# Routed experts: the inner rows are split in halves before they are transposed, and the transpose goes from TensorE to one DMA per tile; the first layer runs three tiles ahead; GpSimd's drains at the ends of blocks are left out

## The chip, the cores and the metric

The kernel runs as one program on one core of a Trainium2 chip. The metric is the device time of one execution in microseconds (us). The engines are PE (TensorE), DVE (VectorE), ACT (ScalarE), POOL (GpSimd) and SP (SyncE, which here only starts transfers); each runs its own instructions in order and waits on semaphores for the others.

## The reference

Two layers of cross attention, each followed by a mixture of experts, on 2 x 1024 rows of 256 values. Cut to the part that the change touches:

```python
def _expert_stack(x, W1, b1, W2, b2):
    h = jax.nn.gelu(jnp.einsum('btd,edf->ebtf', x, W1) + b1[:, None, None, :], approximate=False)
    return jnp.einsum('ebtf,efd->ebtd', h, W2) + b2[:, None, None, :]
...
x = x + jnp.tanh(g_xattn[0]) * _L0_xattn_ref(_layernorm(x), ctx, ...)
x = x + jnp.tanh(g_ffn[0]) * _L0_ffn_ref(_layernorm(x), ...)   # 15 experts, top 3, and 2 shared
x = x + jnp.tanh(g_xattn[1]) * _L1_xattn_ref(_layernorm(x), ctx, ...)
x = x + jnp.tanh(g_ffn[1]) * _L1_ffn_ref(_layernorm(x), ...)   # 8 experts, top 2
```

Each expert maps 256 values to 512 (first layer), applies GELU, and maps them back to 256 (second layer). A row goes only to its chosen experts.

## The kernel before

The program is a row of blocks: start, then for each of the two layers `attention`, `route` (which also computes the two shared experts of layer 0), `experts` and `combine`. A block ends with a meeting of all engines: each engine drains, signals, and goes on when all have signalled. Between the two layers `recycle_semaphores` (line 119) adds two more meetings.

`experts` (line 1013) is where the change is. The rows are sorted by expert into tiles of 128 rows, and each tile has one expert: 62 tiles in layer 0, 39 in layer 1. Values are carried as two float16 halves (high = the cast, low = the rest), so every product is three matmuls: high x high, high x low, low x high. Tile t passes through these steps, each in a function of its engine's block:

- POOL `gather` (line 779): the tile's rows by an indirect DMA into `xin`, four tiles ahead. PE `turn_x` (1081): 2 transposes into `ps_x`. ACT `columns_high` (1134) and DVE `columns_low` (1166): the halves `xh` and `xl`.
- PE `hidden` (1089): 6 matmuls of 512 columns into `ps_h`. DVE `bias_hidden` (1173): loads the tile's expert number into a register, adds the bias, writes `h_pre`. In layer 0 the bias row comes by a DMA of SP (1057), in layer 1 from a table. ACT `active` (1140): GELU, writes `h` (float32, rows by inner columns).
- PE `turn_h` (1099): 4 transposes of float32 into `ps_t`. ACT `hidden_high` (1146) and DVE `hidden_low` (1184): the halves `hh` and `hl` from `ps_t`, already transposed.
- PE `rows_out` (1107): 12 matmuls of 256 columns into `ps_y`. DVE `keep` (1191): adds the output bias, writes `y`. POOL (1069): an indirect DMA scatters the tile to `expert_rows_out`, which `combine` reads.

The order of each engine's work is written by hand in its loop. PE's goes, for each t, `hidden(t+2)`, `turn_h(t+1)`, `rows_out(t)`, `turn_x(t+4)`; DVE's goes `bias_hidden(t+2)`, `hidden_low(t+1)`, `keep(t)`, `columns_low(t+4)`:

```python
for t in range(-2, N):
    if t + 2 < N:
        bias_hidden(t + 2)
    if 0 <= t + 1 < N:
        hidden_low(t + 1)
    if t >= 0:
        keep(t)
    if t + 4 < N:
        columns_low(t + 4)
```

ACT's goes `hidden_high(t+1)`, `active(t+2)`, `columns_high(t+4)`. So on DVE and on ACT the work on `hidden_low` and `hidden_high` is that of the tile before the one whose bias and GELU stand beside it. All of `h`, `hh`, `hl`, `y`, `ps_x` and `ps_y` have two buffers; `ps_h`, `ps_t` and `h_pre` have one.

Of the kernel before, what the change touches and what calls it, by code (L numbers as in the profile page):

```python
# [31 lines left out]
P = 128  # L32
D = 256
# [74 lines left out]
class Build:  # L108
# [10 lines left out]
    def recycle_semaphores(self):  # L119

        self.nc.all_engine_barrier()
        self.nc.clear_and_free_semaphores(self.sems)
        self.nc.all_engine_barrier()
        self.sems = []
# [34 lines left out]
    def start(self):  # L159
        nc = self.nc  # L160
        self.tables(0)
        with ExitStack() as tmp:
# [7 lines left out]
            block = tmp.enter_context(nc.Block())  # L170
# [261 lines left out]
    def attention(self, L):  # L432
# [7 lines left out]
        with ExitStack() as tmp:  # L440
# [36 lines left out]
            block = tmp.enter_context(nc.Block())  # L477
# [23 lines left out]
            def _(pool):  # L501
                for n in steps:
# [21 lines left out]
                    if cfg["shared"] and inside(n - OUT):  # L524
                        c = n - OUT
                        pool.wait_ge(rows_ready, c + 1)
                        if c >= 1:
                            pool.wait_ge(base_step, 2 * c)
                        nc.gpsimd.tensor_scalar(based[:], rows_n[:, c % 2, :], self.tg[:, 2 * L + 1:2 * L + 2], None, ALU.mult).then_inc(base_step, 1)
                        pool.wait_ge(base_step, 2 * c + 1)  # L530
                        nc.gpsimd.tensor_tensor(self.x[:, c, :], self.x[:, c, :], based[:], ALU.add).then_inc(base_step, 1)

# [259 lines left out]
    def route(self, L):  # L792
# [11 lines left out]
        with ExitStack() as tmp:  # L804
# [44 lines left out]
            with nc.Block() as block:  # L849
# [6 lines left out]
                def _(pool):  # L856
# [12 lines left out]
                    for i in range(PARTS):  # L869
                        pool.wait_ge(q["hit"], i + 1)  # L870
                        nc.gpsimd.tensor_tensor(tile_hit[:, i % NB, :, 1, :], hit[:, i % NB], by_slot_tile(pair_no[:, i * PK:(i + 1) * PK]),
                                                ALU.mult).then_inc(q["tile_hit"], 1)
                    for a in range(XB):
                        self.first_gather(pool, a)
# [138 lines left out]
    def experts(self, L):  # L1013
# [4 lines left out]
        streamed = shared > 0  # L1018
        pre = f"l{L}_e_"
        sem = lambda name: self.sem(pre + name)  # L1020
        with ExitStack() as tmp:
# [5 lines left out]
            hh, hl = sb("hh", [P, 2, HC, P], F16), sb("hl", [P, 2, HC, P], F16)  # L1027
# [6 lines left out]
            ps_x, ps_h, ps_t, ps_y = psb("ps_x", [P, 2, 512]), psb("ps_h", [P, HID]), psb("ps_t", [P, HID]), psb("ps_y", [P, 2, 512])  # L1034
            x_turned, xh_ready, xl_ready = sem("x_turned"), sem("xh_ready"), sem("xl_ready")
            h_done, h_biased, h_ready = sem("h_done"), sem("h_biased"), sem("h_ready")
            h_turned, hh_ready, hl_ready = sem("h_turned"), sem("hh_ready"), sem("hl_ready")
# [4 lines left out]
            block = tmp.enter_context(nc.Block())  # L1042
# [7 lines left out]
            if streamed:  # L1050
                @block.sync
                def _(sp):
                    for t in range(N):
                        e = sp.value_load(self.eid[0:1, t:t + 1], min_val=shared, max_val=n_exp - 1)
                        if t >= BB:
                            sp.wait_ge(h_biased, t - BB + 1)
                        sp.dma_start(b1[:, t % BB, :], ins["biases0"][bass.ds(e, 1), 0:HID].broadcast_to([P, HID])).then_inc(b1_in[t % BB], 16)
# [17 lines left out]
            def _(pe):  # L1075
# [13 lines left out]
                def hidden(t):  # L1089
                    pe.wait_ge(xl_ready, t + 1)  # L1090
                    if t >= 1:
                        pe.wait_ge(h_biased, t)
                    for c in range(DC):
                        for part, w in ((xh, 0), (xh, 1), (xl, 0)):
                            mm = nc.tensor.matmul(ps_h[:], part[:, t % 2, c, :], weight(t, w, c * HID, HID),  # L1095
                                                  start=(c == 0 and part is xh and w == 0), stop=(c == DC - 1 and part is xl))
                    mm.then_inc(h_done, 1)

                def turn_h(t):
                    pe.wait_ge(h_ready, t + 1)  # L1100
                    if t >= 1:
                        pe.wait_ge(hl_ready, t)
                    for c in range(HC):
                        mm = nc.tensor.transpose(ps_t[:, c * P:(c + 1) * P], h[:, t % 2, c * P:(c + 1) * P], self.ident[:])  # L1104
                    mm.then_inc(h_turned, 1)

                def rows_out(t):
                    pe.wait_ge(hl_ready, t + 1)
                    if t >= 2:
                        pe.wait_ge(y_ready, t - 1)  # L1110
                    for c in range(HC):
                        for part, w in ((hh, 0), (hh, 1), (hl, 0)):
                            mm = nc.tensor.matmul(ps_y[:, t % 2, 0:D], part[:, t % 2, c, :], weight(t, w, DC * HID + c * D, D),  # L1113
                                                  start=(c == 0 and part is hh and w == 0), stop=(c == HC - 1 and part is hl))
                    mm.then_inc(y_done, 1)
# [4 lines left out]
                for t in range(-2, N):  # L1120
                    if t + 2 < N:
                        hidden(t + 2)
                    if t + 3 < N:
                        e_of[t + 3] = pe.value_load(self.eid[0:1, t + 3:t + 4], min_val=shared, max_val=n_exp - 1)
                    if 0 <= t + 1 < N:
                        turn_h(t + 1)
                    if t >= 0:
                        rows_out(t)
                    if t + 4 < N:
                        turn_x(t + 4)  # L1130

            @block.scalar
            def _(act):
# [20 lines left out]
                for t in range(-2, N):  # L1154
                    if 0 <= t + 1 < N:
                        hidden_high(t + 1)
                    if t + 2 < N:
                        active(t + 2)
                    if t + 4 < N:
                        columns_high(t + 4)  # L1160

            @block.vector
            def _(dve):
# [9 lines left out]
                def bias_hidden(t):  # L1173
# [6 lines left out]
                    nc.vector.scalar_tensor_tensor(out=h_pre[:], in0=ps_h[:], scalar=1.0 / WSCALE,  # L1180
# [23 lines left out]
                for t in range(-2, N):  # L1204
                    if t + 2 < N:
                        bias_hidden(t + 2)
                    if 0 <= t + 1 < N:
                        hidden_low(t + 1)
                    if t >= 0:
                        keep(t)  # L1210
                    if t + 4 < N:
                        columns_low(t + 4)
# [3 lines left out]
    def combine(self, L):  # L1216
# [8 lines left out]
        with ExitStack() as tmp:  # L1225
# [11 lines left out]
            block = tmp.enter_context(nc.Block())  # L1237
# [103 lines left out]
class Dense:  # L1341
# [117 lines left out]
    def pool(self, pool):  # L1459
        for i in range(self.n):  # L1460
# [105 lines left out]
```

## Time and profile before

| what | value |
|---|---|
| median of 3 runs | 862.18 us (860.6 to 865.44) |
| the profiled execution, its own time | 857.99 us |
| span of its trace | 856.0 us |
| TensorE clock granted, mean | 0.94 of full speed |
| PE busy | 739.5 us (86% of the span) |
| PE weight loads busy | 568.3 us (66%) |
| DVE busy | 569.0 us (66%) |
| ACT busy | 405.9 us (47%) |
| POOL busy | 388.3 us (45%) |
| DMA | 96.58 MB, mean 113 GB/s |
| routed experts, layer 0 and layer 1 | about 273 to 484 us, and 691 to 825 us of the span |

Busy time is the sum of an engine's instructions. The ends of matmuls are modelled, so starts of successive matmuls are the safer measure of PE's pace. The drains that end a block are instructions of an engine's queue (POOLq, DVEq) and not counted as busy; the view of a source line shows their start and duration, and that duration includes what the engine still had to finish. The profiled execution is 4.2 us under the median of the three.

### The profile page before, as it was taken

Reading aid. Unit: us, or ns where it says so; the run is one execution under the profiler, and the core shown is the slowest. Engines: PE = TensorE matmul, PEld = TensorE weight load, DVE = VectorE, ACT = ScalarE, POOL = GpSimd, SP = SyncE. Lnnn points to the kernel's source line nnn. Section 1 sums busy time; section 2 is a strip of 40 time slices with the busy share of each in tenths; the row PEclk is TensorE's granted clock in tenths of the full one; section 3 lists DMA queues with packets and bytes.
Section 4 is the critical chain, followed back from the end, with each engine's and each line's share of the span. In section 5 each row is a group of like instructions: output and inputs, shape, how many; then the busy total and the mean of one; then the engine's idle time right before and its main releaser. Section 6 shows DMA issues by size and latency. Waiting matters only on the chain. (4 is left out here: it accounts for less than half of the span.)

```text
span 856.0 us, 17196 instructions
## 1 busy us (share of the span) xinstructions
PE 739.5 (86%) x5328; PEld 568.3 (66%) x5328; DVE 569.0 (66%) x1191; ACT 405.9 (47%) x833; POOL 388.3 (45%) x419
## 2 busy tenths in 40 slices
PE   4699999699996999999999679599995169999947
PEld 2578888556664677777777457488884137777736
DVE  2668888799862666666666356299997836666633
ACT  2166666366662444444444423367773124444424
POOL 2525563545444456565655200444543235565520
PEclk9999999999998999999999888799998579999988
DMA  5102222142335555555555262123224112222209
GB/s 165 52 26 93 93 88 93 56 149 67 127 104 153 148 160 166 160 162 160 159 155 166 99 210 74 50 83 103 93 93 152 70 45 80 83 82 85 82 32 294
DMA packets 53344, 96.58 MB, mean 113 GB/s; under 512 B 9383, under 2 KB 32299, under 8 KB 53133
## 3 DMA queue, kind: packets, MB, share of 16 engines
q1 hardware_dynamic: 43564, 69.00, 26.5%
q0 software_dynamic: 9696, 26.49, 9.4%
q8 instruction: 50, 0.82, 0.4%
q14 instruction: 34, 0.27, 0.1%
HBM read 75.88 MB, written 19.58 MB: 112 GB/s over the span
## 5 line engine op out<-in xcount | busy, mean ns | idle before, releaser
L1069 POOL DMA_INDIRECT expert_rows_out<-l_e_y,dest_of_slot x101 | 99.7, 987 | 125.8 <-DVE l_e_y L1197 125.8
L1113 PE MATMUL l_e_ps_y<-weights,l_e_hh 128*128 x808 | 137.9, 273 | 0.4 <-DVE l_e_hl L1188 0.4
L1095 PE MATMUL l_e_ps_h<-weights,l_e_xh 128*128 x404 | 122.0, 384 | 3.3 <-DVE l_e_h_pre L1180 2.1
L1150 ACT CAST l_e_hh<-l_e_ps_t 128x512 f16<-128x512 f32 x101 | 59.2, 586 | 136.9 <-PE l_e_ps_t L1104 136.9
L781 POOL DMA_INDIRECT l_xin<-rows_normalised,row_of_slot x101 | 99.0, 981 | 48.1 <-issue 29.5
L1113 PE MATMUL l_e_ps_y<-weights,l_e_hl 128*128 x404 | 110.1, 273 | 0.0
L1188 DVE TENSOR_TENSOR l_e_hl<-l_e_ps_t,l_e_hh 128x512 f16<-128x512 f32 x101 | 69.9, 692 | 32.1 <-ACT l_e_hh L1150 32.0
L1113 PEld LDWEIGHTS l_e_ps_y<-weights,l_e_hh 128*128 128x128 f16 x808 | 79.0, 98 | 9.1 <-issue 0.9
L616 PE MATMUL l_ps_ta<-l_vals,weights 128*128 128x102 f32 (+1 forms) x640 | 78.0, 277 | 0.0
L1095 PE MATMUL l_e_ps_h<-weights,l_e_xl 128*128 x202 | 77.6, 384 | 0.0
L616 PEld LDWEIGHTS l_ps_ta<-l_vals,weights 128*128 128x128 f32 (+1 forms) x640 | 74.1, 192 | 0.2
L523 POOL TENSOR_TENSOR rstd<-rstd,neg_half 128x1 f32<-128x1 f32 x32 | 21.3, 666 | 112.7 <-DVE rstd L681 105.2
L1138 ACT CAST l_e_xh<-l_e_ps_x 128x256 f16<-128x256 f32 x101 | 37.6, 372 | 65.8 <-PE l_e_ps_x L1086 65.7
L1144 ACT ACTIVATE l_e_h<-l_e_h_pre 128x512 f32<-128x512 f32 x101 | 63.9, 632 | 7.9 <-DVE l_e_h_pre L1180 7.8
L1464 POOL TENSOR_TENSOR d_hl<-d_h,d_hh 128x512 f16<-128x512 f32 x32 | 44.0, 1376 | 43.7 <-ACT d_hh L1441 43.6
L1180 DVE SCALAR_TENSOR_TENSOR l_e_h_pre<-l_e_ps_h,l_e_b 128x512 f32<-128x512 f32 x62 | 42.9, 692 | 31.2 <-PE l_e_ps_h L1095 31.2
L1104 PEld LDWEIGHTS l_e_ps_t<-ident,l_e_h 128*128 128x128 f32 x404 | 50.3, 140 | 19.9 <-ACT l_e_h L1144 0.9
L708 DVE TENSOR_REDUCE l_smax<-l_ps_s 128x16 f32<-128x1232 f32 x32 | 45.8, 1431 | 25.2 <-PE l_ps_s L543 25.2
L1104 PE MATMUL l_e_ps_t<-ident,l_e_h 128*128 128x128 f32 x404 | 60.7, 273 | 0.4 <-DVE l_e_hl L1188 0.4
L1095 PEld LDWEIGHTS l_e_ps_h<-weights,l_e_xh 128*128 128x128 f16 x404 | 39.7, 98 | 31.2 <-issue 6.4
L1286 PE MATMUL l_c_ps_mix<-weights,l_c_diag 128*128 128x256 f32 x160 | 42.3, 433 | 20.7 <-DMA weights<-expert_rows_out 20.7
L1170 DVE TENSOR_TENSOR l_e_xl<-l_e_ps_x,l_e_xh 128x256 f16<-128x256 f32 x101 | 42.8, 425 | 25.6 <-ACT l_e_xh L1138 18.7
(206 smaller groups left out, 1550.6 us busy)
## 6 DMA issues: line engine op xcount, KB each, us to landing
weights<-in_weights SPq DMA_DIRECT2D x32, 512.0 KB, 3.9
l_e_b<-in_biases SPq DMA_DIRECT2D x62, 256.0 KB, 3.4
d_stage<-in_weights SPq DMA_DIRECT2D x18, 512.0 KB, 4.6
weights<-expert_rows_out SPq DMA_DIRECT2D x16, 384.0 KB, 5.4
rows_normalised<-l_rows_n SPq DMA_DIRECT2D x32, 128.0 KB, 1.7
weights<-expert_rows_out SPq DMA_DIRECT2D x16, 256.0 KB, 4.7
weights<-in_biases SPq DMA_DIRECT2D x1, 3072.0 KB, 11.2
x_all<-in_x SPq DMA_DIRECT2D x4, 512.0 KB, 7.1
```

Of the source, the lines that this page charges most:

```text
L616: mm = nc.tensor.matmul(ps_av[:, w0:w0 + VW, :].rearrange("p h e -> p (h e)"), probs_t[0:chunk_rows(c), c, :], vals[0:chunk_rows(c), n // ...
L708: nc.vector.tensor_reduce(smax[:, a % 2], scores, AX_X, ALU.max).then_inc(smax_done, 1)
L781: self.nc.gpsimd.indirect_dma_start(self.xin[:, a % XB, :], None, self.xd, bass.IndirectOffsetOnAxis(ap=self.row_of_slot[:, a:a + 1], axis ...
L1069: nc.gpsimd.indirect_dma_start(self.yg, bass.IndirectOffsetOnAxis(ap=self.dest_of_slot[:, c:c + 1], axis=0), y[:, c % 2, :], None).then_in ...
L1095: mm = nc.tensor.matmul(ps_h[:], part[:, t % 2, c, :], weight(t, w, c * HID, HID), start=(c == 0 and part is xh and w == 0), stop=(c == DC ...
L1104: mm = nc.tensor.transpose(ps_t[:, c * P:(c + 1) * P], h[:, t % 2, c * P:(c + 1) * P], self.ident[:])
L1113: mm = nc.tensor.matmul(ps_y[:, t % 2, 0:D], part[:, t % 2, c, :], weight(t, w, DC * HID + c * D, D), start=(c == 0 and part is hh and w = ...
L1144: nc.scalar.activation(h[:, t % 2, :], h_pre[:], ACT.Gelu).then_inc(h_ready, 1)
L1150: nc.scalar.copy(hh[:, t % 2].rearrange("p c t -> p (c t)"), ps_t[:]).then_inc(hh_ready, 1)
L1180: nc.vector.scalar_tensor_tensor(out=h_pre[:], in0=ps_h[:], scalar=1.0 / WSCALE, in1=b1[:, t % BB, :] if streamed else bias_row(e_of[t], 0 ...
L1188: nc.vector.tensor_tensor(hl[:, t % 2].rearrange("p c t -> p (c t)"), ps_t[:], hh[:, t % 2].rearrange("p c t -> p (c t)"), ALU.subtract).t ...
L1464: self.nc.gpsimd.tensor_tensor(self.hl[:, i % self.HB, :], self.h[:, i % 2, :], self.hh[:, i % self.HB, :], ALU.subtract).then_inc(self.hl ...
```

## The change

- `hidden_high` and `hidden_low` now read `h`, before any transpose, and write the two halves side by side into `h_parts` (128 rows x 1024 float16).
- `turn_h` leaves PE. SP starts one transposing DMA per tile, from `h_parts` (2 buffers) to `h_t` (3 buffers), both in SBUF: 256 KB a tile, 101 of them. `rows_out` reads `h_t`. In layer 0 the bias transfer of tile t+3 stands behind the transpose of tile t on SP.
- `ps_t` is gone and `ps_h` has two banks. PE's loop runs `hidden` three tiles ahead of `rows_out` (`LEAD`); DVE's and ACT's loops do the bias, the GELU and the halves of one tile in one turn.
- The drain of POOL at the end of all nine blocks is left out, with waits for POOL's last results put in its place, and the two meetings of `recycle_semaphores` signal without drains.

```diff
-        self.nc.all_engine_barrier()
+        self.nc.all_engine_barrier(sem_only=True)
...
-            block = tmp.enter_context(nc.Block())
+            block = tmp.enter_context(nc.Block(no_gpsimd_drain=True))
...
+                def turn_h(t):
+                    sp.wait_ge(hl_ready, t + 1)
+                    if t >= HT:
+                        sp.wait_ge(y_done, t - HT + 1)
+                    sp.dma_start_transpose(h_t[:, t % HT].rearrange("p w c t -> p (w c) t"),
+                                           h_parts[:, t % 2].rearrange("p w n -> p (w n)")).then_inc(h_turned[t % HT], 16)
...
+                for t in range(N):
+                    turn_h(t)
+                    if streamed and t + BB < N:
+                        bias_in(t + BB)
...
                 def rows_out(t):
-                    pe.wait_ge(hl_ready, t + 1)
+                    pe.wait_ge(h_turned[t % HT], 16 * (t // HT) + 16)
...
-                for t in range(-2, N):
-                    if t + 2 < N:
-                        hidden(t + 2)
+                for t in range(-LEAD, N):
+                    a = t + LEAD
+                    if a < N:
+                        hidden(a)
...
-                    if 0 <= t + 1 < N:
-                        turn_h(t + 1)
                     if t >= 0:
                         rows_out(t)
-                    if t + 4 < N:
-                        turn_x(t + 4)
+                    if a + 2 < N:
+                        turn_x(a + 2)
...
                 def hidden_high(t):
-                    act.wait_ge(h_turned, t + 1)
+                    act.wait_ge(h_ready, t + 1)
                     if t >= 2:
-                        act.wait_ge(y_done, t - 1)
-                    nc.scalar.copy(hh[:, t % 2].rearrange("p c t -> p (c t)"), ps_t[:]).then_inc(hh_ready, 1)
+                        act.wait_ge(h_turned[(t - 2) % HT], 16 * ((t - 2) // HT) + 16)
+                    nc.scalar.copy(h_parts[:, t % 2, 0, :], h[:, t % 2, :]).then_inc(hh_ready, 1)
...
+                for a in range(N):
+                    active(a)
+                    hidden_high(a)
+                    if a + 2 < N:
+                        columns_high(a + 2)
...
                 def hidden_low(t):
                     dve.wait_ge(hh_ready, t + 1)
-                    if t >= 2:
-                        dve.wait_ge(y_done, t - 1)
-                    nc.vector.tensor_tensor(hl[:, t % 2].rearrange("p c t -> p (c t)"), ps_t[:], hh[:, t % 2].rearrange("p c t -> p (c t)"),
+                    nc.vector.tensor_tensor(h_parts[:, t % 2, 1, :], h[:, t % 2, :], h_parts[:, t % 2, 0, :],
                                             ALU.subtract).then_inc(hl_ready, 1)
...
-                for t in range(-2, N):
-                    if t + 2 < N:
-                        bias_hidden(t + 2)
-                    if 0 <= t + 1 < N:
-                        hidden_low(t + 1)
-                    if t >= 0:
-                        keep(t)
-                    if t + 4 < N:
-                        columns_low(t + 4)
+                for t in range(-LEAD, N):
+                    a = t + LEAD
+                    if a < N:
+                        bias_hidden(a)
+                    if t >= 0:
+                        keep(t)
+                    if a < N:
+                        hidden_low(a)
+                    if a + 2 < N:
+                        columns_low(a + 2)
```

On DVE, one turn of the loop in the middle of layer 0's tiles, before (the names: `l_e_h_pre` is the row before GELU, `l_e_hl` the low half, `l_e_y` the tile's output, `l_e_xl` the low half of the input; TENSOR_LOAD and ISA bring the expert number into a register):

```order
L1170 TENSOR_TENSOR l_e_xl<-l_e_ps_x,l_e_xh 128x256
L1174 TENSOR_LOAD expert_of_tile
L1174 ISA x2
L1180 SCALAR_TENSOR_TENSOR l_e_h_pre<-l_e_ps_h,l_e_b 128x512
L1188 TENSOR_TENSOR l_e_hl<-l_e_ps_t,l_e_hh 128x512
L1197 ISA
L1197 SCALAR_TENSOR_TENSOR l_e_y<-l_e_ps_y,xt_all 128x256
L1170 TENSOR_TENSOR l_e_xl<-l_e_ps_x,l_e_xh 128x256
```

The same turn with the change (`l_e_h_parts` holds both halves):

```order
L1180 TENSOR_TENSOR l_e_xl<-l_e_ps_x,l_e_xh 128x256
L1184 TENSOR_LOAD expert_of_tile
L1184 ISA x2
L1190 SCALAR_TENSOR_TENSOR l_e_h_pre<-l_e_ps_h,l_e_b 128x512
L1205 ISA
L1205 SCALAR_TENSOR_TENSOR l_e_y<-l_e_ps_y,xt_all 128x256
L1196 TENSOR_TENSOR l_e_h_parts<-l_e_h,l_e_h_parts 128x512
L1180 TENSOR_TENSOR l_e_xl<-l_e_ps_x,l_e_xh 128x256
```

The low half (L1188, now L1196) moved behind the output of an older tile, and it is now that of the tile whose bias (L1190) stands in the same turn; before it was that of the tile before.

On ACT, the same place before (`l_e_hh` is the high half):

```order
L1150 CAST l_e_hh<-l_e_ps_t 128x512
L1144 ACTIVATE l_e_h<-l_e_h_pre 128x512
L1138 CAST l_e_xh<-l_e_ps_x 128x256
L1150 CAST l_e_hh<-l_e_ps_t 128x512
L1144 ACTIVATE l_e_h<-l_e_h_pre 128x512
```

And with the change:

```order
L1156 ACTIVATE l_e_h<-l_e_h_pre 128x512
L1162 CAST l_e_h_parts<-l_e_h 128x512
L1150 CAST l_e_xh<-l_e_ps_x 128x256
L1156 ACTIVATE l_e_h<-l_e_h_pre 128x512
L1162 CAST l_e_h_parts<-l_e_h 128x512
```

The cast of the high half now follows the GELU whose result it reads; before it came ahead of the GELU and read the tile before.

## Rows read from the trace of the kernel before

**Rows 1.** Stretches: busy time by engine, clock, DMA share, GB/s.
```profile
300.00:460.00 160.00, 159.23 (x1166) 118.50 (x1164) 108.66 (x195) 72.39 (x147) 94.69 (x98) 1.00 0.54 161
710.00:810.00 100.00, 100.00 (x739) 75.22 (x738) 68.37 (x123) 45.76 (x92) 60.54 (x62) 1.00 0.25 83
```
**Rows 2.** Timeline of PE in one tile of layer 0: start, duration.
```profile
354.25 0.60 PE L1104 MATMUL l_e_ps_t<-ident,l_e_h 128*128 128x128 f32 x4
354.69 0.38 PE L1113 MATMUL l_e_ps_y<-weights,l_e_hh 128*128 x2
```
**Rows 3.** Line 1180, ns min/median/max, first to last start in us.
```profile
L1180 DVE SCALAR_TENSOR_TENSOR l_e_h_pre<-l_e_ps_h,l_e_b x62: 691/692/693, 277.2 to 476.7; 128x512 f32<-128x512 f32 x62
L1180 DVEq FUSED_REGOPS  x39: 69/69/75, 695.9 to 818.2; - x39
L1180 DVE SCALAR_TENSOR_TENSOR l_e_h_pre<-l_e_ps_h,weights x39: 691/692/692, 696.0 to 818.3; 128x512 f32<-128x512 f32 x39
```
**Rows 4.** Lines 1188, 1144 and 1441, each by itself.
```profile
L1188 DVE TENSOR_TENSOR l_e_hl<-l_e_ps_t,l_e_hh x101: 680/692/693, 280.7 to 821.4; 128x512 f16<-128x512 f32 x101
...
L1144 ACT ACTIVATE l_e_h<-l_e_h_pre x101: 629/633/633, 277.9 to 819.1; 128x512 f32<-128x512 f32 x101
...
L1441 ACT CAST d_hh<-d_h x32: 617/618/620, 176.4 to 262.8; 128x512 f16<-128x512 f32 x32
```
**Rows 5.** Timeline, four pairs of an instruction and its successor.
```profile
259.45 0.69 ACT L1434 ACTIVATE d_h<-d_ps_h,d_b 128x512 f32<-128x512 f32 x1 [1.27 <-PE d_ps_h L1396]
...
260.17 0.62 ACT L1441 CAST d_hh<-d_h 128x512 f16<-128x512 f32 x1
...
281.49 0.42 DVE L1170 TENSOR_TENSOR l_e_xl<-l_e_ps_x,l_e_xh 128x256 f16<-128x256 f32 x1
...
282.24 0.69 DVE L1180 SCALAR_TENSOR_TENSOR l_e_h_pre<-l_e_ps_h,l_e_b 128x512 f32<-128x512 f32 x1 [0.32 <-PE l_e_ps_h L1095]
...
354.89 0.59 ACT L1150 CAST l_e_hh<-l_e_ps_t 128x512 f16<-128x512 f32 x1 [1.36 <-PE l_e_ps_t L1104]
...
355.50 0.69 DVE L1188 TENSOR_TENSOR l_e_hl<-l_e_ps_t,l_e_hh 128x512 f16<-128x512 f32 x1 [0.36 <-ACT l_e_hh L1150]
...
696.00 0.69 DVE L1180 SCALAR_TENSOR_TENSOR l_e_h_pre<-l_e_ps_h,weights 128x512 f32<-128x512 f32 x1 [2.68 <-PE l_e_ps_h L1095]
696.72 0.63 ACT L1144 ACTIVATE l_e_h<-l_e_h_pre 128x512 f32<-128x512 f32 x1 [3.86 <-DVE l_e_h_pre L1180]
```
**Rows 6.** Transfers: KB each, median us from issue to landing.
```profile
l_e_b<-in_biases SPq DMA_DIRECT2D x62, 256.0 KB, 3.4
...
weights<-in_biases SPq DMA_DIRECT2D x1, 3072.0 KB, 11.2
```
**Rows 7.** Timeline, the end of layer 0's experts.
```profile
480.66 0.46 PE L1113 MATMUL l_e_ps_y<-weights,l_e_hh 128*128 x2 [0.18 <-DVE l_e_hl L1188]
...
482.37 0.42 DVE L1197 SCALAR_TENSOR_TENSOR l_e_y<-l_e_ps_y,xt_all 128x256 f32<-128x256 f32 x1 [1.30 <-PE l_e_ps_y L1113]
```
**Rows 8.** Drains: of `route` (L849), `experts` (L1021) and line 123; one timeline row.
```profile
L849 POOLq DRAIN  x1: 8117/8117/8117, 263.4 to 263.4; - x1
...
L849 DVEq DRAIN  x1: 1691/1691/1691, 267.6 to 267.6; - x1
...
L849 POOLq DRAIN  x1: 7157/7157/7157, 683.2 to 683.2; - x1
...
687.37 0.95 POOL L781 DMA_INDIRECT l_xin<-rows_normalised,row_of_slot  x1 [0.30 <-issue]
...
L1021 POOLq DRAIN  x1: 1192/1192/1192, 485.7 to 485.7; - x1
...
L1021 POOLq DRAIN  x1: 6097/6097/6097, 827.1 to 827.1; - x1
...
L123 POOLq DRAIN  x1: 34/34/34, 539.6 to 539.6; - x1
```
**Rows 9.** Line 1482, a subtraction whose two sources are both in SBUF.
```profile
L1482 DVE SCALAR_TENSOR_TENSOR weights<-d_stage,weights x18: 1210/1326/2180, 180.7 to 256.6; 128x1024 f16<-128x1024 f32 x18
```

More of the change, by code:

```diff
@@ L531, in _ @@
                         nc.gpsimd.tensor_tensor(self.x[:, c, :], self.x[:, c, :], based[:], ALU.add).then_inc(base_step, 1)
+                if cfg["shared"]:
+                    pool.wait_ge(base_step, 2 * NT)
+                pool.wait_ge(rows_ready, NT)
+                pool.wait_ge(rstd_done, NT)
             @block.tensor
@@ L847, in route @@
             by_slot_tile = lambda ap: ap.unsqueeze(2).broadcast_to([P, PK, R])
-            with nc.Block() as block:
+            with nc.Block(no_gpsimd_drain=True) as block:
                 if shared:
@@ L1041, in experts @@
             b1_in = [sem(f"b1_in{u}") for u in range(BB)]
-            block = tmp.enter_context(nc.Block())
+            block = tmp.enter_context(nc.Block(no_gpsimd_drain=True))
             def bias_row(e, a, n):
@@ L1090, in hidden @@
                     pe.wait_ge(xl_ready, t + 1)
-                    if t >= 1:
-                        pe.wait_ge(h_biased, t)
+                    if t >= 2:
+                        pe.wait_ge(h_biased, t - 1)
                     for c in range(DC):
                         for part, w in ((xh, 0), (xh, 1), (xl, 0)):
-                            mm = nc.tensor.matmul(ps_h[:], part[:, t % 2, c, :], weight(t, w, c * HID, HID),
+                            mm = nc.tensor.matmul(ps_h[:, t % 2, :], part[:, t % 2, c, :], weight(t, w, c * HID, HID),
                                                   start=(c == 0 and part is xh and w == 0), stop=(c == DC - 1 and part is xl))
                     mm.then_inc(h_done, 1)
[L1099 to L1105, printed above, removed]
                 def rows_out(t):
-                    pe.wait_ge(hl_ready, t + 1)
+                    pe.wait_ge(h_turned[t % HT], 16 * (t // HT) + 16)
                     if t >= 2:
@@ L1111, in rows_out @@
                     for c in range(HC):
-                        for part, w in ((hh, 0), (hh, 1), (hl, 0)):
-                            mm = nc.tensor.matmul(ps_y[:, t % 2, 0:D], part[:, t % 2, c, :], weight(t, w, DC * HID + c * D, D),
-                                                  start=(c == 0 and part is hh and w == 0), stop=(c == HC - 1 and part is hl))
+                        for part, w in ((0, 0), (0, 1), (1, 0)):
+                            mm = nc.tensor.matmul(ps_y[:, t % 2, 0:D], h_t[:, t % HT, part, c, :], weight(t, w, DC * HID + c * D, D),
+                                                  start=(c == 0 and part == 0 and w == 0), stop=(c == HC - 1 and part == 1))
                     mm.then_inc(y_done, 1)
@@ L1179, in bias_hidden @@
                         dve.wait_ge(b1_in[t % BB], 16 * (t // BB) + 16)
-                    nc.vector.scalar_tensor_tensor(out=h_pre[:], in0=ps_h[:], scalar=1.0 / WSCALE,
+                    nc.vector.scalar_tensor_tensor(out=h_pre[:], in0=ps_h[:, t % 2, :], scalar=1.0 / WSCALE,
                                                    in1=b1[:, t % BB, :] if streamed else bias_row(e_of[t], 0, HID),
```

47 lines of the change are left out of this document (23 added, 24 removed).

## The prediction

> **What bounds the kernel now.** I first read the busy time by stretches. In the middle of both expert stages PE is busy all the time at full granted clock, and no other engine passes 69% [rows 1]. So PE sets the pace there. The timeline of one tile shows on what: the four transposes of `turn_h` hold PE for 354.69 - 354.25 = 0.44 us before the first matmul of `rows_out` starts [rows 2]. The pace itself is read from the starts of the bias on DVE, one per tile: (476.7 - 277.2) / 61 = 3.27 us in layer 0 and (818.3 - 696.0) / 38 = 3.22 us in layer 1 [rows 3]. Last I read the drains that end the blocks. In four of them POOL's drain is the last to end, and every engine waits for it [rows 8].
>
> **The change, part by part.** All sums are made against the profiled execution, 857.99 us; the median of the runs shown is 862.18, 4.2 us higher, and I add the difference to that.
>
> PE loses 0.44 us per tile [rows 2]. Its need falls from 3.27 to 2.83 us in layer 0 and from 3.22 to 2.78 in layer 1. If PE stayed the bound this would give 0.44 x 99 = 43.6 us. The question is what the next bound is, and for that I walk through the new order of DVE and ACT, since both run strictly in order.
>
> One turn of DVE is now bias(a), keep(a-3), low half(a), input's low half(a+2). The low half of tile a needs the high half of a, which needs the GELU of a, which needs the bias of a from the same turn. Before, the low half in a turn was that of the older tile, and ACT's work on it ran beside the bias. Now the turn is one chain over two engines:
>
> - bias 0.69 [rows 3]
> - DVE to ACT 0.03: 696.72 - (696.00 + 0.69) [rows 5]
> - GELU 0.63 [rows 4]
> - GELU to cast on ACT 0.03: 260.17 - (259.45 + 0.69) [rows 5]
> - cast of the high half from SBUF 0.62. The shared experts do exactly this cast, 128x512 float32 to float16, in 618 ns [rows 4]
> - ACT to DVE 0.02: 355.50 - (354.89 + 0.59), taken as 0.03 [rows 5]
> - low half 0.69, as before; its first source moves from PSUM to SBUF [rows 4]
> - to the input's low half 0.10, my allowance for one step of the queue
> - from that start to the next bias 0.75: 282.24 - 281.49. It is 0.42 of work and then the load of the expert number, for which the queue is not yet done when the work ends [rows 5]
>
> The sum is 3.57 us a turn in layer 0. Layer 1 adds a register instruction of 0.07 ahead of the bias [rows 3]: 3.64 us. `keep` adds nothing, since its 0.42 us [rows 7] fit into the 1.34 us in which DVE waits for ACT. PE is not in this ring: `ps_h` has two banks, so the matmuls of a+1 are done before the turn of a ends, and 2.83 is less than 3.57. Against the old pace that is (3.57 - 3.27) x 61 = +18.3 us in layer 0 and (3.64 - 3.22) x 38 = +16.0 us in layer 1. So the chain of DVE and ACT takes the place of PE as the bound, 0.3 to 0.4 us above where PE was.
>
> The bounds of this term. The allowance of 0.10 may be 0.03; the low half may take longer from SBUF. The row nearest to it has two SBUF sources and ranges from 1210 to 2180 ns for 1024 columns [rows 9], a factor of 1.8. Of 0.69 us that would be 0.55 us more per tile, +55 us if it met every tile. It is at its short end in most cases there, so I take the short end and keep the other for the range. A gain below 3.5 I exclude: each link has its own row.
>
> The transposing DMA has no row before. The nearest is the bias transfer, also 256 KB on SP's queue, 3.4 us from issue to landing [rows 6]; the farthest is the 3 MB table, 11.2 us. I take 4 us, a little over the near one, since it moves small pieces and shares the rings with the bias. Call it L. Where does it enter? The high half of a+2 writes the buffer that the transfer of a reads, so two turns must hold cast, low half, hand-offs and L: 2 x 3.57 = 7.14 >= 1.38 + L. Up to L = 5.7 us it is covered by the chain above, and `rows_out` three tiles behind covers it as well. If that cover went, each us of L above 5.7 costs half a us a tile. SP's bias transfer for tile t+3 now waits behind the transpose of t; it has more than two turns (7 us) for its 3.4 us, so it stays covered.
>
> The Trainium skill has a rule that speaks against this step: "VectorE: DVE Perf Modes", section "The three transpose paths", prices a 128x128 transpose at 390 ns on TensorE and 1309 ns by the DMA crossbar. A tile's two halves are eight such squares, 10.5 us if they came one after the other (an estimate from that page), and by it the time would be near 1136 us. This trace has no such transfer to hold it against.
>
> What does not shrink is the tail of each stage. Before, from the last bias to the end of the last `keep` is 482.79 - 476.7 = 6.1 us, of which the last 2.1 are `rows_out` and `keep` (482.79 - 480.66) [rows 3, 7]. Now it is bias to low half 2.72, L = 4, hand-offs 0.15, and the same 2.1: 9.0 us. That is +2.9 us in each of two stages, +5.8; it moves one for one with L.
>
> The drains [rows 8]: at `route` of layer 0 POOL drains until 271.5 and DVE until 269.3, so 2.2 us. At `route` of layer 1 POOL drains until 690.4; its last gather is issued by 688.3, so 2.0. At `experts` 1.2 and 6.1: all other engines are done, and what POOL waits for has landed before the drain starts. At the start, the two attention blocks and the two combines I take zero, since another engine ends last there. The meetings of line 123 I take at zero; POOL's drain there is 0.03. Together -11.5 us. If the next block had to wait for what the drain waited for, it would be nearer zero; I keep 0 to -12.
>
> Sum: +18.3 + 16.0 + 5.8 - 11.5 = +28.6 us. That is 886.6 against the profiled execution and 890.8 against the median.
>
> **The rivals.**
>
> (A) PE stays the bound, and the kernel is faster. It would need the DVE-ACT turn under 2.83 us, that is 0.74 us less than the rows add up to. Then: -0.44 x 99 + 5.8 - 11.5 = -49 us, 813 us. For it speaks that PE is the bound now at 100% [rows 1]; against it speaks that the links of the chain are measured one by one. It decides at a turn of 3.27: below that the new kernel is faster in these stages. A weaker form is a turn near 3.3, if the load of the expert number hid behind the other work (0.43 in place of 0.75): turns of 3.25 and 3.32, so -1.2 + 3.8 + 5.8 - 11.5 = -3 us, 859 us, the same.
>
> (B) The DMA becomes the bound. L above 5.7 us stretches the ring over two tiles. With L = 7 the turn is 8.38 / 2 = 4.19 us: 0.92 x 61 + 0.97 x 38 = +93, tails +11.8, drains -11.5: 955 us. At the far end of 11.2 us [rows 6] the turn is 6.3 us, +302 and tails +20: 1170 us. For it speaks that 54% of the DMA engines' time is already taken in layer 0 [rows 1]; against it speaks that 256 KB a tile now land in 3.4 us beside the same traffic, and that layer 1 has only 25% in use. The price that the Trainium skill gives in "The three transpose paths" would make it this rival.
>
> (C) The change does not do what it says at the ends: the drains' time comes back as a wait of the next block. Then the drains give nothing and the time is 902 us. Against it speaks that the data had landed (at `experts`, POOL waits for its scatters first and drains after).
>
> **How the numbers follow.** My forecast (chain of DVE and ACT, drains gone) gets 0.60, with 876 to 905 as its own range; (C) 0.05; (B) 0.22, about half of it under 955; (A) 0.08 in the strong form and 0.05 in the weak one. Predicted is the likeliest, 891 us. The range for 8 in 10 reaches from 868 (the turn at 3.35 with all drains) to 955 (L = 7, or the low half slowed in every tile); left out are (A) and the upper half of (B), 0.2 together. Faster by over 0.5% (which is about what a measurement of this kernel can tell from no change) gets 0.10, within 0.5% 0.04, slower 0.86.
>
> **What the profile will show.** Right: in the middle of both stages PE falls to about 80% busy, the bias starts 3.5 to 3.7 us apart, DVE waits for the high half some 0.9 us a tile (1.34 less `keep`), and the low half is what ends ACT's or SP's wait. L lies between 3.4 and 5.7 us. No drain of POOL ends a block, and `combine` of layer 1 starts some 6 us sooner after the last `keep`. Wrong: PE still at 100% with starts 2.8 us apart (A); ACT's cast or PE's `rows_out` waiting for the transfer in every tile (B). The low half well above 0.69 us would mean that the term is mis-sized by its sources.

## The result and the profile after

The changed kernel takes 1030.47 us (median of 4 runs, 1023.7 to 1031.98) against 861.39 for the kernel before on the same chip (855.49 to 865.44). The ratio is 1.1954 [1.1865, 1.2043], slower by 169 us. The forecast was 891 us with a range of 868 to 955: the sign was right, the size and the cause were not. Ratios and their 95% intervals, here and below, are formed from the fast runs alone (those within 1.5% of the fastest of the same kernel) and not from the medians beside them, so the two can differ by some 0.6%.

The stretches first, one in each layer's experts. The columns are those of [rows 1]: stretch and length in us, busy us (and number of instructions) of PE, PE's weight loads, DVE, ACT and POOL, then granted clock, DMA share, GB/s. The DMA share adds up the times of the packets, and it can pass 1.

```profile
300.00:560.00 260.00, 181.16 (x996) 108.94 (x997) 110.03 (x200) 79.37 (x149) 106.05 (x101) 0.86 0.68 152
820.00:980.00 160.00, 117.87 (x624) 71.60 (x625) 65.83 (x123) 49.62 (x93) 61.93 (x60) 0.83 0.43 101
```

PE is busy 70 to 74% of the time, at a mean clock of 0.86 and 0.83, where it was at 100% and 1.00 [rows 1]. Nothing else is near its limit either: DVE 42%, DMA 68%. When every engine idles for part of the time, the thing to look for is a ring of waits. The pace is read from the bias on DVE, as in [rows 3]:

```profile
L1190 DVE SCALAR_TENSOR_TENSOR l_e_h_pre<-l_e_ps_h,l_e_b x62: 691/692/693, 273.6 to 583.5; 128x512 f32<-128x512 f32 x62
...
L1190 DVE SCALAR_TENSOR_TENSOR l_e_h_pre<-l_e_ps_h,weights x39: 691/692/692, 802.6 to 993.9; 128x512 f32<-128x512 f32 x39
```

That is 309.9 / 61 = 5.08 us a tile in layer 0 and 191.3 / 38 = 5.03 in layer 1, against 3.27 and 3.22. The stages lose 1.81 x 61 + 1.81 x 38 = 179 us, more than the whole kernel does, since the drains give some back. The waits of 320 to 560 us say on what (us in total, times, longest), here PE's largest and the one I had forecast for DVE:

```profile
PE l_e_ps_x L1107 <- DMA l_xin<-rows_normalised,row_of_slot: 72.8, 32, 4.1
...
DVE l_e_h_parts L1196 <- ACT l_e_h_parts L1162: 9.2, 32, 0.7
```

PE waits for the *gathered input rows*, 32 times in 47 tiles, 2.3 us each. In the whole trace of before it waited 1.1 us in 3 times for them. Why they come late is seen on three engines of the timeline between 401 and 414 us (start, duration; in brackets the idle time before, and what ended it):

```profile
401.78 0.69 PE L1107 MATMUL l_e_ps_x<-ident,l_xin 128*128 128x128 f32 x2 [2.89 <-DMA l_xin<-rows_normalised,row_of_slot]
402.26 1.06 PE L1116 MATMUL l_e_ps_h<-weights,l_e_xh 128*128 x2
...
404.82 1.53 PE L1126 MATMUL l_e_ps_y<-weights,l_e_h_t 128*128 x12
...
405.06 0.69 DVE L1190 SCALAR_TENSOR_TENSOR l_e_h_pre<-l_e_ps_h,l_e_b 128x512 f32<-128x512 f32 x1 [1.73 <-PE l_e_ps_h L1116]
405.85 0.63 ACT L1156 ACTIVATE l_e_h<-l_e_h_pre 128x512 f32<-128x512 f32 x1 [2.97 <-DVE l_e_h_pre L1190]
...
406.40 0.59 PE L1116 MATMUL l_e_ps_h<-weights,l_e_xh 128*128 x2
406.51 0.42 DVE L1205 SCALAR_TENSOR_TENSOR l_e_y<-l_e_ps_y,xt_all 128x256 f32<-128x256 f32 x1 [0.75 <-PE l_e_ps_y L1126]
...
407.16 0.69 DVE L1196 TENSOR_TENSOR l_e_h_parts<-l_e_h,l_e_h_parts 128x512 f16<-128x512 f32 x1 [0.23 <-ACT l_e_h_parts L1162]
407.21 1.50 POOL L1090 DMA_INDIRECT expert_rows_out<-l_e_y,dest_of_slot  x1 [4.97 <-DVE l_e_y L1205]
...
407.77 0.42 DVE L1180 TENSOR_TENSOR l_e_xl<-l_e_ps_x,l_e_xh 128x256 f16<-128x256 f32 x1
...
408.17 0.69 DVE L1190 SCALAR_TENSOR_TENSOR l_e_h_pre<-l_e_ps_h,l_e_b 128x512 f32<-128x512 f32 x1
...
409.02 0.97 POOL L785 DMA_INDIRECT l_xin<-rows_normalised,row_of_slot  x1 [0.31 <-issue]
...
413.12 0.69 PE L1107 MATMUL l_e_ps_x<-ident,l_xin 128*128 128x128 f32 x2 [3.95 <-DMA l_xin<-rows_normalised,row_of_slot]
```

Read it as a chain. `turn_x` and `hidden` run from 401.78, `rows_out` starts at 404.82, `keep` at 406.51. POOL has sat 4.97 us waiting for that `keep`; it issues the scatter at 407.21 and, only behind it, the gather at 409.02. The rows are there at 413.12 (4.1 us), and PE, idle for 3.95 us, starts the next `turn_x`. From 401.78 to 413.12 are 11.34 us for two tiles; the mean over layer 0 is 2 x 5.08 = 10.16.

The ring follows from two hand-written orders. POOL's turn n is gather(n+4), then scatter(n-1). PE's order is now `turn_x(t+5)`, `hidden(t+4)`, `rows_out(t+1)`; then `keep(t+1)` on DVE lets POOL issue scatter(t+1), and right behind that stands gather(t+7). So from `turn_x(t+5)` to `turn_x(t+7)` leads one chain over four queues: a ring over *two* tiles. Before, PE's order was `turn_x(t+4)`, `hidden(t+3)`, `turn_h(t+2)`, `rows_out(t+1)`, and the same scatter(t+1) and gather(t+7) closed a ring over *three* tiles. `LEAD` went from 2 to 3, and the four buffers of `xin` and POOL's order did not follow.

The slow clock is part of the price. Three short stretches of the same piece (the clock is the third number from the end):

```profile
402.00:405.00 3.00, 3.00 (x10) 1.27 (x10) 0.42 (x1) 0.37 (x1) 0.24 (x1) 0.51 1.10 224
406.40:409.00 2.60, 2.60 (x20) 1.67 (x17) 2.12 (x4) 1.02 (x4) 1.50 (x1) 1.00 0.03 6
413.10:415.50 2.40, 2.38 (x7) 1.16 (x8) 0.42 (x1) 0.37 (x1) 0.00 (x0) 0.50 0.97 163
```

Right behind each stall of PE the granted clock is 0.51 and 0.50, the lower of its two levels (1.2 GHz), and in between it is 1.00 (2.4 GHz). A pair of matmuls takes 1.06 us at the one and 0.59 at the other (402.26 and 406.40). PE's part of the ring, `turn_x` to `keep`, is 4.73 us from 401.78 on; at full clock it is 1.52 + 1.63 = 3.15 (from 406.18 to 407.70, and on to 409.33).

The transposing DMA, and who waited for it:

```profile
L1069 SPq DMA_TRANSPOSE l_e_h_t<-l_e_h_parts x101: 1232/1271/2360, 276.4 to 996.7; - x101
...
  PE l_e_ps_y L1126: 5.0, 4
...
DMA to landing us min/median/max: 2.7/3.6/6.4
```

It lands in 3.6 us and cost 5.0 us in 101 tiles. The end of layer 1's experts, where before a drain of 6.1 us stood [rows 8]. First the changed kernel, from the last `keep` to the first transfer of `combine`, then the same in the kernel before:

```profile
1001.17 0.42 DVE L1205 SCALAR_TENSOR_TENSOR l_e_y<-l_e_ps_y,weights 128x256 f32<-128x256 f32 x1 [1.79 <-PE l_e_ps_y L1126]
1001.87 0.97 POOL L1090 DMA_INDIRECT expert_rows_out<-l_e_y,dest_of_slot  x1 [1.24 <-DVE l_e_y L1205]
1004.63 6.95 SPq L1253 DMA_DIRECT2D weights<-expert_rows_out  x10
```

```profile
823.86 0.43 DVE L1197 SCALAR_TENSOR_TENSOR l_e_y<-l_e_ps_y,weights 128x256 f32<-128x256 f32 x1 [1.27 <-PE l_e_ps_y L1113]
824.56 0.97 POOL L1069 DMA_INDIRECT expert_rows_out<-l_e_y,dest_of_slot  x1 [0.72 <-DVE l_e_y L1197]
833.45 5.22 SPq L1244 DMA_DIRECT2D weights<-expert_rows_out  x9
```

### The profile page after: what moved, and what is told of

It is laid out like the page before. It is cut to its first block and busy times, and to the rows that moved or that the text cites. A ratio compares the mean times of both kernels' runs of the same rounds, so it can differ in the third digit from the quotient of the medians.

```text
span 1027.4 us, 16417 instructions
## 1 busy us (share of the span) xinstructions
PE 774.6 (75%) x4924; PEld 545.1 (53%) x4924; DVE 563.8 (55%) x1191; ACT 417.1 (41%) x833; POOL 401.8 (39%) x419
## 3 DMA queue, kind: packets, MB, share of 16 engines
q1 hardware_dynamic: 150220, 95.49, 36.0%
## 5 line engine op out<-in xcount | busy, mean ns | idle before, releaser
L1090 POOL DMA_INDIRECT expert_rows_out<-l_e_y,dest_of_slot x101 | 112.3, 1112 | 295.7 <-DVE l_e_y L1205 293.6
L1126 PE MATMUL l_e_ps_y<-weights,l_e_h_t 128*128 x1212 | 177.8, 305 | 5.6 <-DMA l_e_h_t<-l_e_h_parts 5.0
L1126 PEld LDWEIGHTS l_e_ps_y<-weights,l_e_h_t 128*128 128x128 f16 x1212 | 132.8, 111 | 67.5 <-issue 33.7
L1107 PE MATMUL l_e_ps_x<-ident,l_xin 128*128 128x128 f32 x202 | 47.9, 325 | 152.5 <-DMA l_xin<-rows_normalised,row_of_slot 149.5
L1116 PE MATMUL l_e_ps_h<-weights,l_e_xh 128*128 x404 | 146.1, 449 | 5.1 <-DVE l_e_xl L1180 5.0
L1107 PEld LDWEIGHTS l_e_ps_x<-ident,l_xin 128*128 128x128 f32 x202 | 25.9, 160 | 171.5 <-DMA l_xin<-rows_normalised,row_of_slot 165.6
L1116 PE MATMUL l_e_ps_h<-weights,l_e_xl 128*128 x202 | 93.1, 461 | 0.0
L1196 DVE TENSOR_TENSOR l_e_h_parts<-l_e_h,l_e_h_parts 128x512 f16<-128x512 f32 x101 | 71.5, 708 | 31.7 <-ACT l_e_h_parts L1162 31.6
L1190 DVE SCALAR_TENSOR_TENSOR l_e_h_pre<-l_e_ps_h,l_e_b 128x512 f32<-128x512 f32 x62 | 42.9, 692 | 41.1 <-PE l_e_ps_h L1116 40.6
L1162 ACT CAST l_e_h_parts<-l_e_h 128x512 f16<-128x512 f32 x101 | 62.4, 618 | 3.2
L1205 DVE SCALAR_TENSOR_TENSOR l_e_y<-l_e_ps_y,xt_all 128x256 f32<-128x256 f32 x62 | 26.3, 424 | 60.6 <-PE l_e_ps_y L1126 60.6
```

The costliest lines, as they stand in the source:

```text
L1090: nc.gpsimd.indirect_dma_start(self.yg, bass.IndirectOffsetOnAxis(ap=self.dest_of_slot[:, c:c + 1], axis=0), y[:, c % 2, :], None).then_in ...
L1107: mm = nc.tensor.transpose(ps_x[:, t % 2, c * P:(c + 1) * P], xin[:, t % XB, c * P:(c + 1) * P], self.ident[:])
L1116: mm = nc.tensor.matmul(ps_h[:, t % 2, :], part[:, t % 2, c, :], weight(t, w, c * HID, HID), start=(c == 0 and part is xh and w == 0), sto ...
L1126: mm = nc.tensor.matmul(ps_y[:, t % 2, 0:D], h_t[:, t % HT, part, c, :], weight(t, w, DC * HID + c * D, D), start=(c == 0 and part == 0 an ...
L1162: nc.scalar.copy(h_parts[:, t % 2, 0, :], h[:, t % 2, :]).then_inc(hh_ready, 1)
L1196: nc.vector.tensor_tensor(h_parts[:, t % 2, 1, :], h[:, t % 2, :], h_parts[:, t % 2, 0, :], ALU.subtract).then_inc(hl_ready, 1)
```

## The experiments

The theory, G: the ring over POOL's queue sets 5.05 us a tile; without it the kernel is near my forecast. The rival, called D in e1, e2, e3 and e6 and L in e7, e8 and e10: the transposing DMA loads the DMA engines and so makes transfers late. C is my chain of DVE and ACT, for what is left. (These letters are not the landing L and the rival (C) of the prediction.) Edits are against the changed kernel unless said. The profiled executions of e1, e6, e7 and e10 lie 0.4 to 0.7% above their medians. "Pace" is that of the bias, as above, in layer 0 / layer 1.

**e1: one more input buffer.** Each gather then stands one scatter earlier in POOL's queue, and the ring is over three tiles again. (SP also waits for `rows_stored` ahead of the bias table `b2` of the shared experts.)

```diff
-XB = 4
+XB = 5
```

> The changed kernel with five buffers for gathered rows in place of four. G (the ring over GpSimd: scatter of tile t-1, then gather of tile t+5, which TensorE wants right behind rows_out of tile t): one more buffer gives back the tile of slack, PE's wait for l_xin goes, and the bias starts come 3.1 us apart (the distance of the unstalled pairs in the changed kernel) to 3.6 us (my sum for the DVE-ACT chain): 840 to 890 us. D (the transposes load the DMA engines so much that gathers land too late for any nearby buffer count): starts stay near 5 us, 1000 us or more.

Measured 877.48 us (874.99 to 882.77), ratio 1.0196 [1.0156, 1.0236]: 153 us come back through a buffer. Pace 3.72 / 3.27. Its stretches:

```profile
320.00:460.00 140.00, 117.72 (x756) 74.69 (x757) 80.11 (x152) 57.74 (x113) 77.62 (x76) 0.96 1.04 211
740.00:820.00 80.00, 72.70 (x480) 45.30 (x480) 50.91 (x98) 36.49 (x72) 49.69 (x49) 1.00 0.77 162
```

Layer 1 is nearly back at 3.22; layer 0 is not (3.72, expected at most 3.6), and there the DMA share is 1.04. The wait for gathered rows shrank but did not go: 22.3 us in 21 times from 320 to 460 us, and gathers land there in 4.8 us (median) against 4.0 in the same stretch before. ACT's cast of the high half waits for the transpose in 15 of these 38 tiles:

```profile
ACT l_e_h_parts L1162 <- DMA l_e_h_t<-l_e_h_parts: 14.0, 15, 2.7
```

So D is not nothing: it is what G leaves over in layer 0.

**e5: the same slack without a buffer.** POOL's scatter one turn later.

```diff
-                for n in range(N + 1):
+                for n in range(N + 2):
...
-                    if n >= 1:
-                        c = n - 1
+                    if n >= 2:
+                        c = n - 2
```

> The changed kernel with four buffers as it has them, and one edit: GpSimd scatters tile n-2 in turn n in place of n-1, so each gather stands behind an older scatter. G (the order of GpSimd's queue closes the ring, not the number of buffers): the same as with five buffers, 870 to 885 us. If it is the number of buffers: near 1030 us.

877.52 us (870.92 to 880.5), ratio 1.0198 [1.0132, 1.0264], pace 3.62 / 3.36. Two different edits that share only the order of gather and scatter give the same time. It is the order, not the number of buffers.

**e2: the ring in the kernel before.** `XB = 3` there puts each gather one scatter later, a ring over two tiles with none of the change's other parts.

```diff
-XB = 4
+XB = 3
```

> The kernel before with three buffers for gathered rows in place of four; no transposing DMA in it. G: the same ring closes, since a gather is again issued only after the scatter of the tile before: 4.6 to 5.1 us a tile, 990 to 1040 us, and PE waits for l_xin in every second tile. D: without the transposes gathers land in time, 860 to 880 us.

1019.54 us (1017.3 to 1022.57), ratio 1.1867 [1.1817, 1.1917], pace 5.33 / 4.26. PE's waits, 320 to 540 us:

```profile
PE l_e_ps_x L1086 <- DMA l_xin<-rows_normalised,row_of_slot: 57.2, 20, 3.4
```

Nearly the whole loss of the changed kernel is to be had without its transposing DMA and its new lead. Layer 1 is less slow here than there (4.26 against 5.03), and the stretches of both layers show a difference: in layer 1 of this run the clock did not fall.

```profile
320.00:560.00 240.00, 178.19 (x1056) 120.13 (x1056) 98.25 (x176) 65.46 (x132) 85.43 (x88) 0.86 0.31 96
840.00:970.00 130.00, 103.92 (x724) 72.58 (x725) 66.98 (x120) 44.91 (x91) 58.79 (x60) 1.00 0.19 62
```

There the ring can be added up at full clock: PE's part 3.15 + 0.44 for `turn_h`, `keep` 0.42, hand-off 0.28, scatter 0.99, step 0.31, landing 2.8 (median of 840 to 970 us) make 8.4 us by estimate, and two tiles take 2 x 4.26 = 8.5.

**e3: a plain copy for the transpose** (the values of `h_t` are then untransposed, so the products of `rows_out` are wrong; one run).

```diff
-                    sp.dma_start_transpose(h_t[:, t % HT].rearrange("p w c t -> p (w c) t"),
+                    sp.dma_start(h_t[:, t % HT].rearrange("p w c t -> p (w c t)"),
```

> The changed kernel with a plain copy of the same 256 KB from h_parts to h_t in place of the transposing DMA, so the second layer multiplies rows that are not transposed and the output is not the reference's. G: the copy is as much off the ring as the transpose, 4.8 to 5.1 us a tile, 1005 to 1035 us. D: a copy has 128 packets where the transpose has about a thousand, so gathers land sooner and the time falls below 950 us.

1041.11 us, pace 5.40 / 4.76: a little above what G gave, and far from D's 950. The copy lands in 2.3 us, the DMA share of 320 to 560 us falls to 0.44, and the kernel is as slow. With e2, D is out as the cause of the 5.05. The hardware queue's rows (packets, MB, share of 16 engines' span) of before, the changed kernel and this one price the transfer:

```profile
q1 hardware_dynamic: 43564, 69.00, 26.5%
```

```profile
q1 hardware_dynamic: 150220, 95.49, 36.0%
```

```profile
q1 hardware_dynamic: 58108, 95.48, 27.7%
```

With the spans of 856.0, 1027.4 and 1039.4 us that is 226.8, 369.9 and 287.9 us. A tile's transpose takes (369.9 - 226.8) / 101 = 1.42 us of all 16 engines, the copy of the same bytes 0.60.

**e4: only the drains, on the kernel before.** Its core, `no_gpsimd_drain=True` in all blocks, the two `sem_only=True`, and the same waits in their place:

```diff
-            block = tmp.enter_context(nc.Block())
+            block = tmp.enter_context(nc.Block(no_gpsimd_drain=True))
```

> The kernel before with the drains alone changed: no drain of GpSimd at the end of the nine blocks, waits for its last results in their place, and the two meetings between the layers without drains. My sum: -11.5 us, so 850 us or a ratio of 0.987. If the next block has to wait for what the drain waited for: no change, 862 us.

848.16 us (843.12 to 850.45), ratio 0.9867 [0.9831, 0.9902]: 1.33% of 858.53 is 11.4 us (10.4 by the medians), against 11.5 expected.

**e6: first layer two tiles ahead**, so that the ring is over three tiles again.

```diff
-        LEAD, HT = 3, 3
+        LEAD, HT = 2, 3
```

> The changed kernel with the first layer two tiles ahead in place of three. G: turn_x is wanted one tile later against the scatters, as in the kernel before, so the waits for l_xin mostly go; the cover of the transpose shrinks to two turns, which the chain (2.7 us) and the landing (3.6 us) need whole: 3.2 to 3.7 us a tile, 860 to 900 us. D (load of the DMA engines alone made 1030): near 1030 us.

904.94 us (893.96 to 908.31), ratio 1.0488 [1.041, 1.0567], pace 3.92 / 3.51. From 320 to 460 us no wait for gathered rows is left, so G holds, but PE now waits for the transpose, and more than I expected (3.2 to 3.7 us a tile):

```profile
PE l_e_ps_y L1126 <- DMA l_e_h_t<-l_e_h_parts: 31.4, 28, 3.3
```

The third tile was needed to cover the transfer: the fault is not the longer lead but the queue that feeds it, which was left as it was.

**e7: e1 with layer 0's bias transfers left out after the first three** (so most rows of layer 0 get another tile's bias).

```diff
+                    if t >= BB:
+                        return
...
-                        dve.wait_ge(b1_in[t % BB], 16 * (t // BB) + 16)
+                        dve.wait_ge(b1_in[t % BB], 16)
```

> Five buffers, and in layer 0 the bias rows of all tiles after the third are not brought in (the rows of the first three are used again, so the output is not the reference's); this takes 256 KB a tile off the DMA engines and nothing off any other engine's work. L (in layer 0 the DMA engines are full, at 3.72 us a tile): bias starts in layer 0 fall to those of layer 1, 3.1 to 3.3 us, some 845 to 855 us. C (the DVE-ACT chain holds both layers): layer 0 stays at 3.7 us, 877 us.

852.6 us (842.75 to 859.43), ratio 0.9889 [0.9851, 0.9927], pace 3.24 in layer 0 where e1 had 3.72. So with the ring gone, layer 0 is held by the DMA traffic (share 0.75 here, 1.04 in e1), and with that gone too both layers run at 3.24 to 3.33. The edit also takes away the wait for the bias row, but in e1 that was only 2.9 us in 3 times from 320 to 460 us.

**e8: e1 with the halves a tile later**, as in the kernel before: ACT `hidden_high(a-1)`, `active(a)`; DVE `bias_hidden(a)`, `hidden_low(a-1)`, `keep(t)`.

```diff
-                for a in range(N):
-                    active(a)
-                    hidden_high(a)
+                for a in range(N + 1):
+                    if a >= 1:
+                        hidden_high(a - 1)
+                    if a < N:
+                        active(a)
...
+                    if 0 <= a - 1 < N:
+                        hidden_low(a - 1)
```

> Five buffers, and on ACT and DVE the halves of the tile before stand beside the bias and the GELU, as they did before the change, so the chain over one tile no longer closes in one turn. C holds layer 1, which has 3.27 us a tile at 71% DMA share: it falls to 2.8 to 2.95 us, PE's need. L holds layer 0: it stays near 3.6 to 3.7 us. Together 858 to 868 us. If the chain bound nothing: 877 us.

880.18 us (877.93 to 886.43), ratio 1.0258 [1.0195, 1.032], pace 3.94 / 3.05, where 858 to 868 us were expected. Layer 1 gains 0.22 us a tile over e1: the chain of one turn was its bound, though 3.05 is not yet PE's need. Layer 0 loses as much, and DVE's largest wait there (320 to 460 us) is the bias row, which stands behind the later transpose on SP:

```profile
DVE l_e_h_pre L1192 <- DMA l_e_b<-in_biases: 58.3, 33, 2.9
```

**e10: e8 with `XB = 4`, e5's order of POOL, and five bias buffers** (`BB = 5`).

> Both layers by the transposing DMA, halves a tile later, GpSimd's scatter a turn later, four buffers for gathered rows and five for bias rows in place of three. In e8 layer 0 waited for bias rows. L (DMA engines full in layer 0): that wait goes to another transfer and layer 0 stays at 3.5 to 3.8 us a tile, 865 to 880 us. If only the late bias rows held it: 3.0 to 3.2 us, 830 to 840 us.

856.58 us (849.88 to 863.49), ratio 0.9942 [0.991, 0.9974], pace 3.46 / 3.15. Against e8 layer 0 gains 0.48 us a tile; since e1 and e5 differ little there (3.72 and 3.62), most of it should belong to the bias buffers, and late bias rows were part of e8's loss. What is left I put down to the DMA, from its share and from ACT's 14.1 us of waits for transposes and PE's 10.7 for gathers; no run tests it by itself:

```profile
320.00:460.00 140.00, 124.59 (x827) 78.81 (x826) 89.00 (x165) 65.53 (x123) 80.99 (x83) 1.00 1.07 235
```

Both expectations missed here: it came out better than full DMA engines were to allow, and worse than a PE at its bound. And at 235 GB/s it moves more than e1 did in the same stretch (211 GB/s), so e1's share of 1.04 was not yet a hard limit: part of its loss was transfers that came late, not engines that could do no more.

**e9: the transposing DMA in layer 1 alone.** Layer 0's experts as in the kernel before; layer 1 with the DMA, the halves a tile later, e5's order of POOL; no drains.

> Layer 0 as in the kernel before (transposes on TensorE), layer 1 by the transposing DMA with the halves a tile later and GpSimd's scatter a turn later, four buffers, no drains of GpSimd. Layer 1 has DMA to spare. From the kernel before without drains (ratio 0.987): layer 1 goes from 3.22 to 3.05 us a tile, -6.5 us, and its tail grows by 3 us: 844 to 850 us, ratio 0.978 to 0.99. If the DMA transpose gave nothing even here, the ratio stays at 0.987 or above.

837.48 us (836.93 to 843.87), ratio 0.9762 [0.9723, 0.98], 2.4% faster than the kernel before, better than expected. The bias in both layers:

```profile
L1185 DVE SCALAR_TENSOR_TENSOR l_e_h_pre<-l_e_ps_h,l_e_b x62: 690/692/693, 273.0 to 471.2; 128x512 f32<-128x512 f32 x62
```

```profile
L1395 DVE SCALAR_TENSOR_TENSOR l_e_h_pre<-l_e_ps_h,weights x39: 690/692/693, 688.1 to 801.9; 128x512 f32<-128x512 f32 x39
```

3.25 and 2.99. The drains give 11.4 us and layer 1 122.3 - 113.8 = 8.5 (first to last bias, before and here): 19.9 of the 20.9 us between the medians. Of the 0.44 us a tile that PE gives up, layer 1 so keeps half; what holds the other half stays open, and so does what the transposing DMA, the later halves and the later scatter are worth there one by one.

## Why the prediction was wrong

- **The step that failed** is the walk through the new order. It went through DVE, ACT, PE and SP, and left POOL out, as its own program is hardly touched. "PE is not in this ring" holds for the ring of DVE and ACT; the wait of `turn_x` for the gathered rows, in which PE stands with POOL, has no term in the sum and no rival. But the change moves `turn_x` a tile closer to POOL's oldest scatter, and that closed a ring of two tiles. Shown from both sides: e1 and e5 open it (-153 us each, by medians), e2 closes it in the kernel before (+161 us). Its price, with the PE part and the hand-off from the trace after: PE's part 3.15 us, `keep` 0.42 and hand-off 0.28, scatter 0.99, step 0.31, and the gather's landing of 3.7 us (median in the trace of before) make 8.85 us. Over three tiles that is 2.95 a tile and hidden, over two 4.43, or some 117 us more in both stages. Twice 5.05 is 1.25 us more than 8.85. In the two tiles shown above, which took 11.34, the difference of 2.49 is 1.58 of PE's work at the fallen clock, 0.51 of a scatter of 1.50 in place of 0.99, and 0.40 of a later landing (4.1).
- **The turn of DVE and ACT was mis-sized.** 3.57 us forecast, and anything below 3.5 excluded; two successive biases in a fast pair start 408.17 - 405.06 = 3.11 us apart. From the input's low half to the next bias I took 0.75; it is 408.17 - 407.77 = 0.40, since the load of the expert number stands in the trace from 407.4, while DVE is still at the low half. (In the pair that I had read it stands only from 281.5, beside the input's low half, and the row puts the 0.32 us of idle time down to PE's matmuls; so 0.75 was a pair with waits in it, not the length of a step.) From the low half to the input's I took 0.69 + 0.10; it is 407.77 - 407.16 = 0.61. The hand-off from bias to GELU is 0.10 (405.85 less 405.75), not 0.03. That is -0.35 - 0.18 + 0.07 = -0.46. Cast, GELU and low half were as forecast (0.62, 0.63, 0.69 us), so the far end by [rows 9] didn't occur. The pace with ring and DMA load gone is 3.24 to 3.33 (e7; layer 1 of e1), the weak form of rival (A). That this chain was the bound in layer 1 is shown by e8.
- **The landing L was right** (3.6 us, forecast 4), and so rival (B), L above 5.7 us, did not happen, though its span of times holds 1030: that is chance. It is taken here as a median; single ones took up to 6.4. What I had not costed was the room that the transfer takes: 0.54 x 3.27 = 1.77 us of DMA a tile in layer 0 [rows 1] and 1.42 make 3.19, just under a tile's time of 3.27. Even this sum is too low: share times pace is 1.04 x 3.72 = 3.87 us in e1 and 1.07 x 3.46 = 3.70 in e10, so the same transfers take longer beside each other. With the ring open this load is what holds layer 0 at 3.5 to 3.7 us (e7 against e1; e5; e10), and the sign of rival (B), ACT's cast waiting for the transfer, then does appear (e1), only at a lower price than its 4.19 us a tile for L = 7.
- The Trainium skill, "VectorE: DVE Perf Modes", section "The three transpose paths", gives 1309 ns for one 128x128 square (bfloat16) by DMA. Here eight of them landed in 3.6 us together, so they do not add up one after the other, and the 10.5 us that I made of it did not come. The Trainium skill, "DMA: Bandwidth & Descriptors", section "Latency and other measured facts", gives 261 GB/s for transposing transfers with a non-contiguous middle dimension, 1.0 us for 256 KB by estimate; the 1.42 us of all 16 engines here are more, and the measurement decides.
- **The drains were right**: -11.5 forecast, -11.4 in e4, and rival (C) is out. `combine` of layer 1 starts its first transfer 3.0 us after the end of the last `keep` (1004.63 - 1001.59), where before it was 833.45 - 824.29 = 9.2 us; the forecast had some 6 us sooner.
- **The tails** came to +3 and +2 us in place of +5.8: 592.77 - 583.5 = 9.3 in layer 0 (the last `keep` starts at 592.35), 1001.59 - 993.9 = 7.7 in layer 1, against 6.1 and 6.0. Together: 179 + 5 - 11.4 = 173, and the spans differ by 171.4.

## What to carry to other kernels

When a loop is made to run further ahead, count for every queue that feeds it, also those whose code stays, which older instruction its issue now stands behind; a buffer ring that was deep enough for one lead closes a cycle at the next. Price a new transfer twice, by its landing and by the share of the DMA engines that it takes, and add that share to the one in the row of the stretch; here a sum just under the tile's time was already too much. And put it only where both fit: here layer 1, with 25% of the DMA in use, gained from it (3.22 to 2.99 us a tile in e9), and layer 0, with 54%, did not (3.27 to 3.46 at best, in e10).

## What the runs showed of the hardware

- A transposing DMA in SBUF of 256 KB holds SP's queue for 1.23 to 2.36 us, lands in 2.7 to 6.4 us (median 3.6), makes some 1056 packets ((150,220 - 43,564) / 101) where a copy makes 144 ((58,108 - 43,564) / 101), and takes 1.42 us of all 16 engines against 0.60.
- A stall fed itself: after 2.9 and 3.95 us of idle PE the granted clock stood at half, the matmuls behind were slower, and so the next gather was issued later. In layer 1 of e2, where PE waited for gathers 23 times in 130 us (the longest 2.4 us), the clock stayed at 1.00. Over layer 0 of the changed kernel, PE's work came to 181.16 / 260 x 5.08 = 3.54 us a tile.
- DVE's queue loaded a register while the instruction before still ran (from 407.4, with the low half running from 407.16 to 407.8), where the instruction ahead of the load (the input's low half) had nothing to wait for: 0.40 us from its start to the next bias. In the pair of [rows 5] it started only 0.03 us after the end of ACT's cast that it reads (281.10 + 0.36), the load began with it, and it was 0.75.
- The same traffic took more of the DMA engines with the ring open: 3.87 and 3.70 us of all 16 a tile in layer 0 (e1, e10), against 3.19 by the sum of both prices.
